# Building a sparse matrix by blocks: each group's base moved to its own first step

### What is the reference?

```python
edge_index = jnp.stack([src, dst])
x = _layernorm(x + gcn_two_layers(x, edge_index, W1, b1, W2, b2))   # relu, norm = dinv[src] * dinv[dst]
x = _layernorm(x + relational_gru(x, relvectors, w_ih, ..., src, dst, edge_type_16))
x = _layernorm(x + edge_attention(x, edge_index, edge_weight, edge_attr_64, ...))
x = _layernorm(x + gcn_one_layer(x, edge_index, W, b))
# in each graph layer: agg = segment_sum(msg[src], dst)
```

### What does the change do?

A group's base becomes the window of its own first step. That step's matmul goes to the fixed start of the region and opens the sum there, in place of the clearing matmul over the first 200 columns. Whether the group's first window is also the last one of the group before is compared in `prepare`, spread over the partitions by a small matmul, and held as a factor of 1 or 0 for each group; VectorE's addition now multiplies the old block by it. Only 5 of 6 places per group are kept, so that a batch loads 20 places and not 24. The two new semaphores are left out of the diff.

```diff
--- before.py
+++ after.py
@@ -147,6 +147,7 @@
         key_up = sc.sb("key_up", [P, 2, HALF_B])
         win_b = sc.sb("win_b", [1, BUILD_STEPS])
         base = sc.sb("base", [1, BUILD_GROUPS])
+        again = sc.sb("again", [1, BUILD_GROUPS])
         hist_at = sc.sb("hist_at", [1, 10, 3, 4])
         hist_packed = sc.sb("hist_packed", [1, 10, 3])
 
...
@@ -354,15 +355,19 @@
 
             by_group = win_b[:, :].rearrange("o (g k) -> o g k", k=BUILD_GROUP)
             own(nc.vector.tensor_scalar(win_b[:, :], win_b[:, :], float(BUILD_WINDOWS - 1), None, ALU.min))
-            own(nc.vector.memset(base[:, 0:1], 0.0))
-            own(nc.vector.tensor_copy(base[:, 1:], by_group[:, 0:BUILD_GROUPS - 1, BUILD_GROUP - 1]))
+            own(nc.vector.memset(again[:, 0:1], 1.0))
+            own(nc.vector.tensor_tensor(again[:, 1:], by_group[:, 1:, 0], by_group[:, 0:BUILD_GROUPS - 1, BUILD_GROUP - 1],
+                                        ALU.is_equal))
+            nc.vector.nop().then_inc(compared, 1)
+            own(nc.vector.tensor_copy(base[:, :], by_group[:, :, 0]))
             in_pairs = base[:, :].rearrange("o (m t) -> o m t", t=2)
             own(nc.vector.scalar_tensor_tensor(keep["base"][:, :], in_pairs[:, :, 1], float(BASE_PACK), in_pairs[:, :, 0],
                                                ALU.mult, ALU.add))
             own(nc.vector.tensor_tensor(by_group, by_group, base[:, :].unsqueeze(2).broadcast_to(
                 [1, BUILD_GROUPS, BUILD_GROUP]), ALU.subtract))
             own(nc.vector.scalar_tensor_tensor(win_b[:, :], win_b[:, :], 1.0, win_b[:, :], ALU.min, ALU.add))
-            own(nc.vector.tensor_scalar(keep["offset"], win_b[:, :], float(SLOT_COLS), None, ALU.mult))
+            own(nc.vector.tensor_scalar(keep["offset"].rearrange("o (g k) -> o g k", k=BUILD_GROUP - 1),
+                                        by_group[:, :, 1:], float(SLOT_COLS), None, ALU.mult))
 
             dve.wait_ge(x_loaded, 16)
             own(nc.vector.tensor_reduce(scale.peak[:, :], x_all[:, :, :], AX.XY, ALU.max, apply_absolute_value=True))
@@ -378,6 +383,8 @@
             own(nc.vector.reduce_sum(deg[:, :], counts[:, :].rearrange("p (w r) -> p w r", r=RELS), axis=AX.X))
             own(nc.vector.tensor_scalar(deg[:, :], deg[:, :], 1.0, None, ALU.add))
             nc.vector.nop().then_inc(counted, 1)
+            dve.wait_ge(same_spread, 1)
+            own(nc.vector.tensor_copy(keep["same"], sums[:, 4, 0:BUILD_GROUPS]))
             dve.wait_ge(rooted, 1)
             own(nc.vector.reciprocal(keep["dinv"][:, :], root[:, :]))
             scale.on_vector(nc, dve, own)
@@ -486,6 +493,9 @@
                              skip_group_check=True).then_inc(summed, 1)
             pe.wait_ge(moved_b, 2)
             scale.on_tensor(nc, pe, keep["ident"][:, :])
+            pe.wait_ge(compared, 1)
+            nc.tensor.matmul(sums[:, 4, 0:BUILD_GROUPS], keep["ident"][0:1, 0:1].broadcast_to([1, P]), again[:, :],
+                             start=True, stop=True).then_inc(same_spread, 1)
 
             pe.wait_ge(turned, 1)
             for g in range(turns):
@@ -595,8 +605,10 @@
                 dve.wait_ge(added, n * BATCH_GROUPS + g + 2)
                 dve.sem_inc(tick, 1)
                 at = adj[:, :, bass.ds(columns[g], BUILD_W)]
-                nc.vector.tensor_tensor(at, at, part[:, g % 2, 0:BUILD_COLS].rearrange("p (s w) -> p s w", w=BUILD_W),
-                                        ALU.add).then_inc(added, 1)
+                nc.vector.scalar_tensor_tensor(
+                    at, at, keep["same"][:, bass.ds(n * BATCH_GROUPS + g, 1)],
+                    part[:, g % 2, 0:BUILD_COLS].rearrange("p (s w) -> p s w", w=BUILD_W), ALU.mult, ALU.add).then_inc(
+                        added, 1)
 
             def batch(n, slot, columns, after=True):
 
@@ -662,20 +674,21 @@
                     pe.sem_inc(tick, 1)
                     pe.wait_ge(copied, n * BATCH_GROUPS + g + 1)
                     pe.sem_inc(tick, 1)
-                    nc.tensor.matmul(part[:, g % 2, 0:BUILD_COLS], zero[:, 0:P], zero[:, 0:BUILD_COLS], start=True,
-                                     stop=True)
                     for b in range(1, REGION_COLS // 512):
                         nc.tensor.matmul(part[:, g % 2, b * 512:b * 512 + BUILD_W], zero[:, 0:P], zero[:, 0:BUILD_W],
                                          start=True, stop=True)
                     for k in range(g * BUILD_GROUP, (g + 1) * BUILD_GROUP):
-                        last = nc.tensor.matmul(part[:, g % 2, bass.ds(at[k], BUILD_COLS)], row_hot[:, slot, k // 2, :, k % 2],
-                                                col_hot[:, slot, k // 2, :, k % 2], start=False, stop=True,
+                        first = k % BUILD_GROUP == 0
+                        to = (part[:, g % 2, 0:BUILD_COLS] if first else
+                              part[:, g % 2, bass.ds(at[k - k // BUILD_GROUP - 1], BUILD_COLS)])
+                        last = nc.tensor.matmul(to, row_hot[:, slot, k // 2, :, k % 2],
+                                                col_hot[:, slot, k // 2, :, k % 2], start=first, stop=True,
                                                 skip_group_check=True)
                     last.then_inc(summed, 1)
 
             def places(n):
                 return nc.values_load_multi_w_load_instructions(
-                    keep["offset"][0:1, bass.ds(n * BUILD_BATCH, BUILD_BATCH)], engines=[mybir.EngineType.PE],
+                    keep["offset"][0:1, bass.ds(n * (BUILD_BATCH - BATCH_GROUPS), BUILD_BATCH - BATCH_GROUPS)], engines=[mybir.EngineType.PE],
                     min_val=0, max_val=REGION_COLS - SLOT_COLS,
                     skip_runtime_bounds_check_because="the chip counted these places itself")[1]
 
@@ -2225,8 +2238,10 @@
             keep["key_of"] = halves[:, 2 * BUILD_STEPS:]
             keep["tables"] = tables
             places = tables[0:1, BUILD_STEPS + BUILD_COLS:].bitcast(I32)
-            keep["offset"] = places[:, 0:BUILD_STEPS]
-            keep["base"] = places[:, BUILD_STEPS:BUILD_STEPS + BUILD_GROUPS // 2]
+            keep["offset"] = places[:, 0:BUILD_STEPS - BUILD_GROUPS]
+            keep["base"] = places[:, BUILD_STEPS - BUILD_GROUPS:BUILD_STEPS - BUILD_GROUPS // 2]
+            same_at = BUILD_STEPS + BUILD_COLS + BUILD_STEPS - BUILD_GROUPS // 2
+            keep["same"] = tables[:, same_at:same_at + BUILD_GROUPS]
             keep["attr_slots"] = tables[:, 0:2 * PEAK_COLS].rearrange("p (s e) -> p s e", s=2)
             keep["attr_parts"] = tables[:, 0:2 * SPLIT_COLS].bitcast(F16).rearrange("p (s a e) -> p s a e", a=2, s=2)
             keep["attr_raw"] = tables[:, 2 * SPLIT_COLS:4 * SPLIT_COLS].rearrange("p (s e) -> p s e", s=2)
```

More of the change, by code:

```diff
@@ L168, in prepare @@
          away, chosen_e, chosen_b, picked_e, moved_e, kept_e, rows_made, rows_moved, stored, picked_b, moved_b, own_sem,
-         rel_hots, hots, used, summed, counted, rooted, turned, turned_out, rel_stored, tick, grouped) = (
+         rel_hots, hots, used, summed, counted, rooted, turned, turned_out, rel_stored, tick, grouped, compared, same_spread) = (
              sc.sem(n) for n in (
@@ L173, in prepare @@
                  "rows_made", "rows_moved", "stored", "picked_b", "moved_b", "own", "rel_hots", "hots", "used",
-                 "summed", "counted", "rooted", "turned", "turned_out", "rel_stored", "tick", "grouped"))
+                 "summed", "counted", "rooted", "turned", "turned_out", "rel_stored", "tick", "grouped", "compared", "same_spread"))
         block = sc.block()
```

### Where does the old version spend its time?

How to read it: one execution, slowest core, us unless ns; L and a number is a source line. 1 busy time by engine, 2 the same in 40 slices (tenths; PEclk the granted TensorE clock), 3 DMA queues, 4 the chain that set the end, 5 groups by cost and what they waited for, 6 DMA issues and landing times. The chain is left out here.

```text
span 2061.7 us, 39738 instructions
## 1 busy us (share of the span) xinstructions
PE 1732.9 (84%) x9097; PEld 1037.3 (50%) x9098; DVE 1315.5 (64%) x3164; ACT 848.9 (41%) x1616; POOL 566.9 (27%) x542
## 2 busy tenths in 40 slices
PE   4666666499999979959967669999979999988998
PEld 2444444245655544435534336566546566555555
DVE  8776777524434431124778759999959999976323
ACT  2055555300111111112321148888858888874100
POOL 1000000001101100000002077777747777731000
PEclk8565656599999989979988879999989999999999
DMA  3000000595344453451211278888858878858300
GB/s 95 4 1 0 0 0 0 173 303 167 100 136 132 122 152 112 119 175 59 71 48 51 89 226 236 232 234 234 235 152 235 234 228 233 247 175 255 99 22 24
DMA packets 231584, 278.94 MB, mean 135 GB/s; under 512 B 79561, under 2 KB 194939, under 8 KB 231405
## 3 DMA queue, kind: packets, MB, share of 16 engines
q0 software_dynamic: 41264, 142.11, 22.6%
q1 hardware_dynamic: 190157, 134.89, 22.5%
HBM read 225.47 MB, written 51.43 MB: 134 GB/s over the span
## 5 line engine op out<-in xcount | busy, mean ns | idle before, releaser
L1721 POOL DMA_INDIRECT edge_kv<-kv,edges_src_row x440 | 486.6, 1106 | 155.1 <-issue 133.9
L1798 ACT ACTIVATE edge_d_kv<-edge_ps_d,third_d_scale 128x512 f32<-128x512 f32 x440 | 264.8, 682 | 10.1 <-PE edge_ps_d L1739 10.1
L1003 PE MATMUL layers_sums<-first_adj 128*128 128x512 f16 (+2 forms) x1200 | 232.3, 355 | 0.0
L1771 PE MATMUL edge_ps_m<-edge_message,edge_hot 128*128 128x256 f32 x880 | 220.9, 395 | 7.2 <-issue 0.2
L1882 DVE SCALAR_TENSOR_TENSOR edge_prod<-edge_prod,edge_d_kv 128x256 f32<-128x256 f32 x440 | 185.9, 429 | 40.1 <-ACT edge_d_kv L1798 0.9
L638 ACT ACTIVATE first_adj<-build_part 128x1200 f32 x136 | 159.3, 1171 | 119.4 <-PE build_part L671 99.0
L1737 PE MATMUL edge_ps_d<-third_w_high,edge_attr 128*128 128x512 f16 x440 | 169.4, 385 | 18.1 <-issue 10.7
L1003 PEld LDWEIGHTS layers_sums<-first_adj 128*128 128x128 f16 x1200 | 117.6, 98 | 115.2 <-issue 8.7
L1771 PEld LDWEIGHTS edge_ps_m<-edge_message,edge_hot 128*128 128x128 f32 x880 | 153.0, 191 | 40.4 <-issue 0.4
L1738 PE MATMUL edge_ps_d<-third_w_low,edge_attr 128*128 128x512 f16 x440 | 169.3, 385 | 0.0
L1739 PE MATMUL edge_ps_d<-third_bias_parts,third_bias_row 128*128 128x512 f16 x440 | 168.9, 384 | 0.0
(11 more groups left out here) (338 smaller groups left out, 2548.7 us busy)
## 6 DMA issues: line engine op xcount, KB each, us to landing
adj_copy<-first_adj SPq DMA_DIRECT2D x5, 3200.0 KB
edge_dst_all<-dst_place SPq DMA_DIRECT2D x110, 128.0 KB
edge_attr<-attr_parts SPq DMA_DIRECT2D x440, 32.0 KB
first_tables<-attr_t POOLq DMA_DIRECT2D x32, 416.0 KB, 3.8
first_tables<-attr_t SPq DMA_DIRECT2D x64, 208.0 KB, 2.6
attr_parts<-first_tables SPq DMA_DIRECT2D x128, 104.0 KB, 2.5
ending_ring<-adj_copy SPq DMA_DIRECT2D x4, 3200.0 KB
edge_kv<-kv,edges_src_row POOLq DMA_INDIRECT x440
```

The lines of the kernel that those rows point to most:

```text
L1003: last = nc.tensor.matmul(sums[:, g % 2, h, 0:width(c)], parts(p, s)[:, part * D + h * P:part * D + (h + 1) * P], matrix(p, c, s), start=( ...
L1721: nc.gpsimd.indirect_dma_start(kv[:, step % (RING * G), :], None, io["kv"], bass.IndirectOffsetOnAxis(ap=src_row[:, step:step + 1], axis=0 ...
L1771: last = nc.tensor.matmul(to, hot[:, m % 2 * G + k, :], message[:, m % 2 * G + k, :], start=(k == 0), stop=True, skip_group_check=True)
L1798: nc.scalar.activation(d_kv[:, m % 2 * G + k, :], ps_d[:, k, :], ACT.Silu, scale=d_scale[:, 0:1]).then_inc(activated, 1)
```

### How long did it take before?

| what | value |
| --- | --- |
| median of 3 runs | 2057.26 us (2052.17 to 2058.71) |
| the profiled execution | 2063.34 us, its span 2061.7 us |
| TensorE busy | 1732.9 us (84%) |
| VectorE busy | 1315.5 us (64%) |
| build blocks, 128x200 matmul, L671 | x816, 147.9 us, 339 ns each |
| clearing matmul 128x200, L665 | x136, 43.0 us, 316 ns each |
| clearing matmul 128x8, L668 | x408, median 168 ns |
| ScalarE copy 128x1200, L638 | x136, 159.3 us, 1171 ns each; idle before 119.4 us |
| VectorE addition 128x200, L598 | x136, median 362 ns |
| the build, 109 to 379 us | PE 174.19, VectorE 186.85, ScalarE 158.83 us busy; granted clock 0.64 |

### Faster or slower?

Faster: a run takes 0.69% less time than it did.

The changed kernel took 2041.49 us (median of 6 runs, 2034.03 to 2043.09) beside 2053.84 us for the kernel before in the same comparison; the ratio is 0.9931, with a 95% interval of 0.9911 to 0.9951. So it is faster by 0.7%, or 14 us (10 to 18) by that ratio; the two medians alone differ by 12 us. The forecast was 2040 us, 2030 to 2051.

What follows compares the result with a forecast made beforehand. The prediction took TensorE's serial issue of matmuls and register loads to pace the build: 0.55 us a batch, 34 times, is 19 us, less 2 us on VectorE; 2057 less 17 gives 2040 us, range 2030 to 2051.

Steps and rivals of the forecast that it cites:

- 0.55 us in each of 34 batches: Matrix build: fewer register loads and no clearing matmul save 0.55 us a batch, 19 us in all.
- 2 us lost: VectorE's addition in the build: a computed address for the factor loses some of the gain, taken as 2 us.
- the idle row: Profile row before the change: TensorE idle 2.34 us between batches, where the places are loaded into registers.
- A rival from the same rows: Register load between batches: fixed latency, four fewer save nothing; part of the case for about 2065 us, slower given 0.04.
- The term of the load: Register load between batches: near 0.1 us a register, four of 24 fewer save about 0.35 us a batch.
- The clearing matmul in the last group: Last group of a batch: dropping the clearing matmul saves about 0.1 us of TensorE's issue.
- In the first group the clearing matmul: First group of a batch: without the clearing matmul, ScalarE's copy starts about 0.12 us earlier.
- The strongest case against the forecast: Build: four fewer loads save nothing, address work of 0.2 us an addition makes VectorE the bound; about 2065 us; slower given 0.04.

### Why was the prediction right, and where two of its terms were not?

**What was forecast, and the cause.** The forecast was 17 us less, by 0.55 us in each of 34 batches less 2 us lost; the time fell by 14 us (10 to 18), and the trace puts 16.4 us in the build, 0.495 us a batch. The main cause is time of TensorE's sequencer between one batch and the next. It issues the last group's matmuls and loads the next batch's places into registers with nothing else to cover it. That stretch, from a batch's last group to the next batch's first, fell from 3.37 to 2.99 us, 0.39 us a batch in the mean or 12.8 us in all, most of it through four fewer registers: the load instruction fell from 1.617 to 1.360 us, and with a load of 24 registers put back alone the stretch was 3.25 us and the build 8.4 us longer.

**The reading that carried it.** In the kernel before, that stretch was 3.37 us where the last group's matmuls ran at the lower clock and 3.38 us where they ran at the higher. A stretch that doesn't move with TensorE's clock isn't the array's arithmetic, whatever engine the idle row names. The rows name ScalarE, whose copy had long ended. A rival from the same rows was that the load has a fixed latency, so that fewer registers save nothing. It fell: four more registers cost 0.256 us and twelve more 0.77 us, both 0.064 us each, on one line. With 32 registers the kernel was slower than before the change (ratio 1.0057, 1.0039 to 1.0075).

The Trainium skill, page "Runtime: NRT & Kernel Launch", section "Instruction fetch mechanics", gives a register load about 200 ns per register, and on that page these loads come from HBM. Here the places lie on chip and the runs show 64 ns, so for this kernel the measurement decides. By the page's figure four registers would have been 0.8 us a batch, an estimate twice the whole measured gain of the stretch.

**The term of the load was too large.** I divided the idle time of 2.34 us by 24 and took nearly 0.1 us a register, then 0.35 us a batch for four of them (0.39 would follow). The measured price is 0.064 us, 0.26 us a batch and 8.4 us in all. The load instruction with 24 registers took 1.62 us. From its end to the next group's first matmul it is another 0.81 us, a row of the sequencer's wait instructions, and after the change, with 20 registers, it is 0.84 us. That part doesn't depend on the registers, and dividing the idle time by their number spread it over them.

**The clearing matmul in the last group was put down to the wrong thing, with the right size.** I said that dropping it would save 0.1 us of issue there. Put back alone, it left the stretch at 2.99 us: a matmul at a fixed place costs the sequencer nothing that shows. The 0.12 us that were saved belong to something that the forecast never named: the group's first block has a fixed place now, and each place taken from a register has an instruction of its own before the matmul. With three more blocks of the last group at fixed places the stretch fell from 2.99 to about 2.60 us, 0.12 to 0.14 us each. The traces show the same in the change itself. The last group had six of these instructions before and has five after, 0.124 to 0.129 us apart, and the sequencer's time from the group's last wait instruction to the load fell from 1.055 to 0.900 us. With the clearing matmul put back alone it was still 0.900 us. The kernel with only the first block's place back in a register wasn't run. The sum hardly noticed, since the size was right by luck. The Trainium skill, page "TensorE: Matmul & The Clock Gate", section "Step-by-step: what each phase is for", says that matmuls can be decoded in hardware without the sequencer's microcode, or else take it about 62 ns each. The traces fit the first, since one matmul more added nothing to a time of the sequencer that stayed at 0.900 us. The setting itself no run here shows.

**In the first group the clearing matmul did count.** The forecast had ScalarE's copy start 0.12 us earlier. From a batch's first matmul to that copy it was 1.61 us before (300.86 to 302.47) and 1.45 us after (311.44 to 312.89), 0.16 us less. 200 columns at 1.2 GHz, the level that the clock had there, are 0.167 us. That would be 5.4 us in 34 batches, but with the clearing matmul put back alone the build was only 3.4 us longer.

**Most of the difference was the clock, which the forecast left out.** The granted clock over the build fell from 0.64 to 0.54 of full speed, and was 0.61 with the clearing matmul back: less work on TensorE in the same pattern, and the higher level of 2.4 GHz came in fewer batches. Before, four of 34 batches had 1.41 or 1.46 us from the second to the third group where the rest had 1.66 or 1.72; after, none. The first three stretches of a batch were 4.37 us in the mean before, against 4.44 (1.20 + 1.72 + 1.52) at the lower level, so the higher level had been worth 0.07 us a batch, 2.3 us; after it was 4.27 against 4.28, worth about 0.5 us. So some 1.8 us of the clearing matmul's 5.4 went back to the clock, which leaves 3.6. This share is worked out from the starts of the groups; no run holds the clock still. The 3.4 us with the matmul put back come about a little differently: there the clock gave back about 1.2 us (4.39 us for the three stretches), and the other 0.8 us are the last stretch, shorter in the five batches whose last group started late.

**VectorE was allowed 2 us, and cost none.** The forecast expected additional work for the factor's address. The addition itself grew, from 362 to 421 ns, and in one batch of four the third group now starts 0.42 us late (2.14 us behind the second in place of 1.72): the batch in which VectorE also loads its own registers, in 0.60 us, and stands 0.87 us idle before its one-hot tables. But the fourth group then follows it after 1.09 us and not 1.52, because its own release comes from ScalarE's second copy, which is not late. With the plain addition put back, 13.7 us of TensorE's waiting for VectorE disappeared, nearly all of it into waiting for ScalarE, and the build took 253.1 us, as with the factor. The strongest case against the forecast, that VectorE becomes the bound and the time about 2065 us, is thereby out, though not by much: when three more fixed places took a further 0.38 us from each batch's last stretch, the build got 10.4 us shorter and not 12.6.

**The account.** Registers 8.4 us, the first block's fixed place 4.0 (0.12 times 33), the clearing matmul 3.4 with the clock's share taken off: 15.8 of 16.4 us. The forecast's terms for the same three were 12, 3.4 (for the wrong cause) and 4, less 2 for VectorE. So the path and the main term's kind were right, but that 17 came so near to 16.4 is partly luck: the load was put 3.5 us too high, and the loss on VectorE, which didn't come, 2 us too high.

### What carries over to other kernels?

When an engine stands idle between two batches and the time from the last release to the next start is the same at both clocks, count what its sequencer does there, that is registers to load and places that come from registers, and leave the matmuls' arithmetic aside. Find the price of one by loading more of them; dividing an idle time by their number puts its fixed part on each. A wait that is absorbed by the next stretch costs nothing: look at the sum of two stretches before an engine is called the bound. Work taken from TensorE in a stretch with many gaps may cost some of the higher clock.

### What did the runs show of the hardware that was not expected?

- One load instruction of 20, 24 and 32 registers: 1360, 1617 and 2132 ns, so 0.064 us for each register more, and 0.07 us that don't depend on their number.
- A matmul at a fixed place added to a stretch bound by TensorE's sequencer: 0.00 us (2.99 with and without). A place from a register: 0.12 to 0.14 us each, with one sequencer instruction (median 44 ns) ahead of the matmul.
- Granted clock over the build with one 200-column matmul of a group's seven removed: 0.64 to 0.54, and 0.61 with it back.
- VectorE's 128x200 addition into half-precision data from PSUM: 362 ns plain, 421 ns with a factor for each partition.
